# Two-layer gated-recurrence and attention kernel: stages moved to other slots, the first batch's chain on VectorE, weighted values in nine bursts, keys stored ahead of query loads

### What does this kernel compute?

```python
for batch in 8:                                   # x: 512 x 128, f32
    h  = layernorm(x)*(1+ca0) + sa0               # layer 0, recurrence
    u, z, g = split(rmsnorm(h) @ W_in + b_in)     # 32 channels each
    s_t = (1-dt_t)*s_{t-1} + dt_t*tanh(u W_x+b_x) # dt = sigmoid(z W_dt+b_dt)
    x  = x + ga0*(h + (s*sigmoid(g)) @ W_out + b_out)
    h  = layernorm(x)*(1+cb0) + sb0               # layer 0, feed-forward
    d  = shift(h) - h
    x  = x + gb0*sigmoid(mix_r(h,d) W_r)*(relu(mix_k(h,d) W_k)**2 W_v)
    h  = layernorm(x)*(1+ca1) + sa1               # layer 1, attention
    S  = causal(q k^T / sqrt(8)); p = exp(S - rowmax(S))
    x  = x + ga1*((p v)/(sum(p)+exp(bias)) @ Wo + bo)
    h  = layernorm(x)*(1+cb1) + sb1               # layer 1, feed-forward
    x  = x + gb1*ffn(h)
```

### What does the change do?

Twenty stages get other slot numbers. The filler counts of the first batch are lowered. Weighted values go in nine bursts, one in each of nine successive slots, of 256 columns for four heads, where there were five bursts in every second slot, four of them of 512 columns. For the first batch the scale and shift, the RMS sum and normalization, the small variance sums, the feed-forward difference and the second residual are made by VectorE; for the last batch the difference and the final residual. The key parts are stored before the query stacks are loaded, and in the first batch the key stores and loads are issued by ScalarE. A factor of the RMS norm moves into the weights.

```diff
-BURSTS = {3: 0, 5: 1, 7: 2, 9: 3, 11: 4}
-BURST_TILES = ((0,), (1, 7), (2, 6), (3, 5), (4,))
+BURSTS = (((0, 0, 256),), ((0, 256, 512),), ((1, 64, 320),), ((1, 320, 512), (7, 448, 512)),
+          ((2, 128, 384),), ((2, 384, 512), (6, 384, 512)), ((3, 192, 448),), ((3, 448, 512), (5, 320, 512)),
+          ((4, 256, 512),))
 NBURST = len(BURSTS)
+FIRST_BURST = 3
...
-T_STD0 = 7
-T_HAT0 = 12
-T_MOD = 25
-T_H = 29
-T_SQ = 33
-T_SUM = 35
+T_STD0 = 8
+T_HAT0 = 13
+T_MOD = 26
+T_H = 25
+T_SQ = 35
+T_SUM = 37
...
-T_GATE0 = 43
-T_UZG = 44
-T_SCAN = 46
+T_GATE0 = 39
+T_UZG = 46
+T_SCAN = 48
...
-T_LN1 = 55
-T_STD1 = 57
-T_HAT1 = 60
+T_LN1 = 56
+T_STD1 = 59
+T_HAT1 = 59
...
-T_V = 90
+T_V = 88
 T_STORE_Q = 85
-T_STACK_Q = 87
-T_STORE_K = 88
+T_STORE_K = 87
+T_STACK_Q = 88
 T_STACK_K = 92
-T_GATE1 = 104
-T_ROW = 106
-T_MAX = T_ROW + SLOTS
-T_COL = T_ROW + 2 * SLOTS
-T_PV = T_COL + SLOTS
-T_TURN = T_PV + SLOTS + 2
-T_LOAD_GB = 165
-T_OC = T_TURN + 2 * SLOTS + 5
-T_X3 = T_OC + 7
+T_GATE1 = 103
+T_ROW = 104
+T_MAX = 114
+T_COL = 123
+T_PV = 134
+T_TURN = 146
+T_LOAD_GB = 164
+T_OC = 171
+T_X3 = 179
...
-T_K1 = T_X3 + 15
-T_KV1 = T_X3 + 18
-T_OUT = T_X3 + 19
+T_K1 = 195
+T_KV1 = 197
+T_OUT = 198
...
-BUSY_FIRST = {T_UZG: 4, T_X1: 32, T_HC0: 36, T_R0: 28, T_K0: 5, T_KV0: 8, T_HC1: 42, T_Q: 6, T_K: 5, T_ROW: 84}
+BUSY_FIRST = {T_UZG: 4, T_X1: 30, T_HC0: 28, T_R0: 20, T_K0: 5, T_KV0: 8, T_HC1: 34, T_Q: 6, T_K: 5, T_ROW: 40}
...
+        def store_keys(eng, b, q):
+
+            parts_ready(eng, 1, b)
+            slot = 0
+            for part in range(PARTS):
+                m = PARTS - part
+                eng.dma_start(k_dram[q, slot:slot + m].rearrange("j d h l -> (d h) j l"),
+                              qk_part[:, 1, part].unsqueeze(1).broadcast_to([P, m, L]))\
+                    .then_inc(s["k_stored"], 16)
+                slot += m
...
-                if T == T_H:
-
+                if T == T_H and not first:
+
+                    if isinstance(b, int) and b == 1:
+                        pool.wait_ge(s["mix0_done"], 2)
...
-                    act.wait_ge(s["pv_step"], floor0(NBURST * (2 * b + g // 2 - 1) + k // 2 + 1))
+                    act.wait_ge(s["pv_step"], floor0(NBURST * (2 * b + g // 2 - 1) + min(2 * (k // 2 + 1), NBURST)))
...
+                if isinstance(b, int) and b == 0 and T == T_STORE_K:
+                    store_keys(act, b, q)
+                if isinstance(b, int) and b == 0 and T == T_STACK_K:
+                    stack_keys(act, b, q)
...
-            busy(36, pv_bank)
+            busy(14, col_bank[0])
...
-                pe.wait_ge(s["exp_done"], NU * (NG * b + 2 * h + 1) + min(2 * burst + 2, NU))
-                for i in BURST_TILES[burst]:
+                pe.wait_ge(s["exp_done"], NU * (NG * b + 2 * h + 1) + min(2 * (burst // 2) + 2, NU))
+                for i, lo, hi in BURSTS[burst]:
                     for j in range(4):
                         unit, c0 = PROB_AT[j % 2, i]
-                        mm = pe.matmul(pv_bank[32 * j:32 * (j + 1), HP * i:L], v_aug[:, q, i, 4 * h + j, :],
-                                       probs[:, j // 2, unit, c0:c0 + L - HP * i], start=(i == 0),
+                        c0 -= HP * i
+                        mm = pe.matmul(pv_bank[32 * j:32 * (j + 1), lo:hi], v_aug[:, q, i, 4 * h + j, :],
+                                       probs[:, j // 2, unit, c0 + lo:c0 + hi], start=(burst == 0),
                                        stop=(burst == NBURST - 1), skip_group_check=True)
                 mm.then_inc(s["pv_step"], 1)
...
-                if k in BURSTS:
-                    weigh(b, q, h, BURSTS[k])
+                if k is not None and FIRST_BURST <= k < FIRST_BURST + NBURST:
+                    weigh(b, q, h, k - FIRST_BURST)
...
+            dve.wait_ge(s["ln0_hat"], NT)
+            dve.wait_ge(s["mod_loaded"], 16)
+            nc.vector.tensor_tensor(x_hat[0][:, :, :], x_hat[0][:, :, :], over(mod[:, 0, 1]), ALU.mult)\
+                .then_inc(s["h_scaled"], 1)
+            dve.wait_ge(s["h_scaled"], 1)
+            nc.vector.tensor_tensor(h_tok[:, :, :], x_hat[0][:, :, :], over(mod[:, 0, 0]), ALU.add)\
+                .then_inc(s["h_done"], 1)
...
+            rms_sum(0)
...
+            nc.vector.tensor_tensor(h_norm[:, :, :], h_tok[:, :, :], along(h_rms[:, :]), ALU.mult)\
+                .then_inc(s["hn_done"], 1)
...
+                elif T == T_DIFF0 and first:
+                    diff(0, b)
+                elif T == T_DIFF1 and last:
+                    diff(1, b)
...
+                if T == T_X2 and first:
+                    dve.wait_ge(s["kv0_done"], b + 1)
+                    nc.vector.tensor_tensor(x2[:, :, :], x1[:, :, :], ffn_out[0][:, :, :], ALU.add)\
+                        .then_inc(s["x2_done"], 1)
+                if T == T_OUT and last:
+                    dve.wait_ge(s["kv1_done"], b + 1)
+                    nc.vector.tensor_tensor(x3[:, :, :], x3[:, :, :], ffn_out[1][:, :, :], ALU.add)\
+                        .then_inc(s["x4_done"], 1)
```

More of the change, by code:

```diff
@@ L35 @@
 RMS_EPS = 1e-8
-LOADS = 2 * (PARTS + 1)
 ROW_UNITS = (((0, 7, 0),), ((1, 7, 0),), ((0, 6, 0), (0, 0, 448)), ((1, 6, 0), (1, 0, 448)),
@@ L83 @@
 T_K = 81
-T_REST_Q = 81
+T_REST_Q = 80
 T_REST_K = 83
@@ L89 @@
 T_PART3_K = 86
-T_V = 90
+T_V = 88
 T_STORE_Q = 85
-T_STACK_Q = 87
-T_STORE_K = 88
+T_STORE_K = 87
+T_STACK_Q = 88
 T_STACK_K = 92
-T_GATE1 = 104
-T_ROW = 106
-T_MAX = T_ROW + SLOTS
-T_COL = T_ROW + 2 * SLOTS
-T_PV = T_COL + SLOTS
-T_TURN = T_PV + SLOTS + 2
-T_LOAD_GB = 165
-T_OC = T_TURN + 2 * SLOTS + 5
-T_X3 = T_OC + 7
[L104 to L111, removed]
-T_K1 = T_X3 + 15
-T_KV1 = T_X3 + 18
-T_OUT = T_X3 + 19
+T_GATE1 = 103
[7 more added lines that the diff above has]
+T_X3 = 179
+T_LN3 = 181
+T_STD3 = 183
+T_GATE2 = 189
+T_HAT3 = 185
+T_HC2 = 189
+T_DIFF1 = 190
+T_MIX1 = 192
+T_R1 = 194
+T_K1 = 195
+T_KV1 = 197
+T_OUT = 198
 assert T_OUT < PERIOD * DEPTH
-BUSY_FIRST = {T_UZG: 4, T_X1: 32, T_HC0: 36, T_R0: 28, T_K0: 5, T_KV0: 8, T_HC1: 42, T_Q: 6, T_K: 5, T_ROW: 84}
+BUSY_FIRST = {T_UZG: 4, T_X1: 30, T_HC0: 28, T_R0: 20, T_K0: 5, T_KV0: 8, T_HC1: 34, T_Q: 6, T_K: 5, T_ROW: 40}
 BUSY_LAST = {T_OC: 7, T_X3: 5, T_HC2: 36, T_R1: 28, T_K1: 5, T_KV1: 10}
@@ L241, in build @@
         ln2_stat ln2_mv ln2_rs ln2_hat ln3_stat ln3_mv ln3_rs ln3_hat
-        h_scaled h_done h_sq_done h_sum_done rms_step hn_done gh_done xh_done wog_done wg0_done
+        h_scaled h_done h_sq_done h_sum_done rms_done hn_done gh_done xh_done wog_done wg0_done
         hn_ps hn_copied uzg_ps g_done ut_done dt_done
@@ L246, in build @@
         hc1_ps hc1_done q_ps q_full k_ps k_full v_ps v_done
-        part1_done rest_done part2_done part3_done parts_stored stacks_loaded
+        part1_done rest_done part2_done part3_done q_stored k_stored q_stacks k_stacks
         gbo_done xbo_done wog1_done wg1_done
@@ L289, in half_at, with parts_ready, stack_keys @@
             return None, None
+        def parts_ready(eng, n, b):
+            for done in ("part1_done", "part2_done", "part3_done"):
+                eng.wait_ge(s[done], 2 * b + n + 1)
+                stand_alone(eng, b)
+        def store_keys(eng, b, q):
[7 more added lines that the diff above has]
+                slot += m
+        def stack_keys(eng, b, q):
+            eng.wait_ge(s["k_stored"], 16 * PARTS * (b + 1))
+            stand_alone(eng, b)
+            eng.wait_ge(s["k_stacks"], 16 * 2 * b)
+            stand_alone(eng, b)
+            eng.wait_ge(s["col_ready"], floor0(NU * NG * (b - 1)))
+            stand_alone(eng, b)
+            for half in range(2):
+                eng.dma_start(by_half(k_stack[HALF * half:HALF * (half + 1), q], half),
+                              k_dram[q].rearrange("j d (t s) l -> s (j d) t l", s=2)[half])\
+                    .then_inc(s["k_stacks"], 16)
         def blocks(t):
@@ L374, in stage @@
                     load(gb1[:, :], row, "gb1_loaded")
[L375 to L410, removed]
@@ new lines, in stage @@
+                first = isinstance(b, int) and b == 0
+                if T == T_STORE_Q:
+                    parts_ready(sp, 0, b)
+                    load(q_dram[q].rearrange("j d h l -> (d h) j l"), qk_part[:, 0], "q_stored")
+                elif T == T_STORE_K and not first:
+                    store_keys(sp, b, q)
+                elif T == T_STACK_Q:
+                    sp.wait_ge(s["q_stored"], 16 * (b + 1))
+                    stand_alone(sp, b)
+                    sp.wait_ge(s["q_stacks"], 16 * 2 * PARTS * b)
+                    stand_alone(sp, b)
+                    sp.wait_ge(s["col_ready"], floor0(NU * NG * (b - 1)))
+                    stand_alone(sp, b)
+                    for half in range(2):
+                        row = HALF * half
+                        for m in range(PARTS, 0, -1):
+                            load(q_stack[row:row + HD * m, q],
```

(84 more changed lines are left out.)

5 lines of the change are left out of this document (2 added, 3 removed).

### What does the profiler show before the change?

The page is one execution under the profiler, slowest core; times in us unless marked ns, Lnnn a source line. Parts: engine busy times, 40 slices in busy tenths (PEclk is TensorE's granted clock), DMA queues, the critical chain, the costliest instruction groups (busy, mean ns, idle before and its releaser), DMA issues.

```text
span 599.0 us, 15436 instructions
## 1 busy us (share of the span) xinstructions
PE 495.2 (83%) x5650; PEld 298.3 (50%) x5650; DVE 375.3 (63%) x1049; ACT 299.0 (50%) x525; POOL 239.7 (40%) x376
## 2 busy tenths in 40 slices
PE   7587448778798898889788988898989897899795
PEld 4476236354445454455445543555456453555454
DVE  5545434686737686688567785777587763867322
ACT  3222401364655456656375557555765573556621
POOL 2534641554434255526353635454444330310211
PEclk9699759678977799899898989899999997999999
DMA  4200260053006201530045003700170045000000
GB/s 126 69 19 0 66 141 1 19 134 66 14 19 141 54 25 36 130 65 25 12 94 127 25 1 89 140 25 2 51 161 2 3 95 116 3 25 4 2 23 19
DMA packets 40777, 32.50 MB, mean 54 GB/s; under 512 B 7157, under 2 KB 39414, under 8 KB 40702
## 3 DMA queue, kind: packets, MB, share of 16 engines
q1 hardware_dynamic: 38398, 30.76, 22.3%
q10 hardware_dynamic: 2304, 0.73, 0.5%
HBM read 19.43 MB, written 11.56 MB: 52 GB/s over the span
## 4 chain that ended last, share of the span: by engine, by line
PE 49%; DVE 26%; issue 11%; POOL 5%; ACT 4%; SPq 2%; DMA 1%; DVEq 1%; POOLq 0%; ACTq 0%
PE row_bank L795 9%; PE pv_bank L823 9%; DVE row_max L1062 7%; PE col_bank L810 6%; DVE stats L946 4%; DVE x_hat L957 4%; PE front L745 4%; PE pv_bank L753 3%; PE end L745 3%; POOL rstd L462 2%; PE front L739 2%; SPq L320 2%; PE end L913 2%; PE front L903 2%; PE front L907 2%
## 5 line engine op out<-in xcount | busy, mean ns | idle before, releaser
L1062 DVE TENSOR_REDUCE row_max<-row_bank 128x1 f32<-128x384 f32 (+3 forms) x448 | 183.5, 453 | 130.4 <-PE row_bank L783 130.0
L662 ACT ACTIVATE probs<-col_bank 128x512 f32<-128x512 f32 x288 | 167.3, 594 | 112.6 <-PE col_bank L783 109.2
L795 PE MATMUL row_bank<-k_stack,q_stack 96*64 96x512 bf16 (+7 forms) x1024 | 121.6, 310 | 38.6 <-DVE row_max L1062 32.4
L810 PE MATMUL col_bank<-q_stack,k_stack 102*64 102x512 bf16 (+7 forms) x1024 | 116.4, 299 | 8.8 <-DMA q_stack<-max_rows 5.6
L795 PEld LDWEIGHTS row_bank<-k_stack,q_stack 96*64 96x64 bf16 x1024 | 42.0, 113 | 117.4 <-DVE row_max L1062 69.9
L823 PE MATMUL pv_bank<-probs,v_aug 128*32 128x512 f32 (+7 forms) x1024 | 81.6, 426 | 0.0
L783 PE MATMUL row_bank<-mask_row,identb 128*64 128x128 bf16 (+1 forms) x576 | 65.0, 222 | 0.0
L783 PE MATMUL col_bank<-mask_col,identb 128*64 128x128 bf16 (+1 forms) x576 | 64.5, 221 | 0.0
L810 PEld LDWEIGHTS col_bank<-q_stack,k_stack 102*64 102x64 bf16 x1024 | 47.5, 115 | 21.9 <-ACT probs L662 7.3
L753 PE MATMUL pv_bank<-mask_row,identb 128*128 128x256 bf16 x334 | 43.4, 293 | 3.7 <-POOL max_wide L450 3.0
L823 PEld LDWEIGHTS pv_bank<-probs,v_aug 128*32 128x32 f32 x1024 | 25.3, 110 | 33.4 <-issue 25.8
(11 more groups left out here) (152 smaller groups left out, 748.1 us busy)
## 6 DMA issues: line engine op xcount, KB each, us to landing
k_stack<-k_parts SPq DMA_DIRECT2D x16, 384.0 KB
q_parts<-qk_part SPq DMA_DIRECT2D x8, 384.0 KB, 2.6
q_stack<-q_parts SPq DMA_DIRECT2D x16, 192.0 KB
k_parts<-qk_part SPq DMA_DIRECT2D x8, 384.0 KB, 3.7
mod<-mod_rows SPq DMA_DIRECT2D x8, 320.0 KB, 3.3
x_in<-in_L_attn_x SPq DMA_DIRECT2D x8, 256.0 KB, 2.8
q_stack<-q_parts SPq DMA_DIRECT2D x16, 128.0 KB
k_parts<-qk_part SPq DMA_DIRECT2D x8, 256.0 KB, 4.6
```

Source lines behind the costliest of these rows:

```text
L662: nc.scalar.activation(probs[:, g % 2, k], col_bank[(g + k) % 2][:, :], ACT.Exp)\
L795: pe.matmul(dst[HP * half:HP * (half + 1), c0:c0 + size], q_stack[0:KA, q, t, HP * i:HP * (i + 1)], k_stack[0:KA, q, 2 * t + half, 0:size] ...
L810: pe.matmul(dst[HP * half:HP * (half + 1), c0:c0 + size], k_stack[0:KB, q, 2 * t + half, HP * i:HP * (i + 1)], q_stack[0:KB, q, t, HP * i: ...
L1062: op = nc.vector.tensor_reduce(dst[:, pair, i:i + 1], src[:, c0:c0 + HP * (i + 1)], AX_X, ALU.max)
```

### How long did it take before?

| | |
|---|---|
| median of 3 runs | 603.15 us (602.33 to 605.15) |
| the profiled execution's own time | 600.83 us |
| its span on the core | 599.0 us |
| TensorE (matmul) busy | 495.2 us, 83% |
| VectorE (DVE) busy | 375.3 us, 63% |
| ScalarE (ACT) busy | 299.0 us, 50% |
| GpSimd (POOL) busy | 239.7 us, 40% |
| mean granted TensorE clock | 0.916 |

### What happened to the run time?

The edit saved 6.5% of the run time.

The changed kernel takes 560.35 us (median of 4, 558.25 to 563.05) against 602.74 us of the kernel before on the same chip: a ratio of 0.935 (95% interval 0.930 to 0.939), 42 us less. The prediction said 583 us, with 568 as its lower bound.

What follows compares the result with a forecast made beforehand. It took the first batch's serial start and the 455 us of attention, with engines handing over two score banks, as bounds. Start 11 to 13 us, end 4 and middle 4 us less gave 583 us, 568 to 597; faster 0.88.

Steps and rivals of the forecast that it cites:

- the attention's term: Attention, middle of the kernel: burst time added, against waits for row maxima won back; net 4 us less, very uncertain.
- The start: First batch's serial chain up to the first score: filler, first difference, key stores and VectorE work, 11 to 13 us less.
- less filler on TensorE: Start: filler matmuls stand on the chain of waits; 36 to 14 frees about 3.8 us, 84 to 40 about 5.7 us.
- a first difference without a delay of GpSimd: Start: GpSimd answered the first difference 2.78 us late; VectorE now makes it, counted as 2.8 us less.
- key stores ahead of the query loads: Start: key stores no longer wait behind six query loads; stacks land some 4 us sooner, so no wait replaces the filler.
- some VectorE work: Start: other VectorE work saves 1 to 3 us; four added whole-tile operations are charged 2 us.
- The price of the short bursts: Attention: 4.9 us of bursts per half before, 5.8 us after, about 13 us more over sixteen halves.
- the short bursts would win most of it back: Attention: one short burst in each slot should win back most of TensorE's 28.7 us wait for row maxima.
- The end: Last batch: the last difference and last sum move, two slots fewer between scores and output; 4 us less.
- The 2.48 us gap of the last difference: End: the last difference loses this gap in the chain of waits, within the 4 us taken there.
- two slots closer: End: two slots fewer between scores and output, within the 4 us taken there.
- The feared other side: Strongest opposite: added burst time stays exposed, shorter filler leaves first attention at the lower clock; about 609 us, slower 0.06.

### Why was the prediction wrong in size: the slot numbers carry most of the gain, and the short bursts lose time?

The changed kernel took 560.35 us against 602.74 before, 42 us less, where 20 us less were forecast. The direction was right. The main cause of the gain is the new slot numbers: with them alone put back to the old ones the kernel took 592.4 us, 32 us more than with them. The step that failed is the attention's term: it was put at 4 us less, won by the short bursts, and the slot numbers were put at nothing there. Measured, the attention took 27.2 us less, and all of that was lost again with the old slot numbers put back.

- **The start: more than forecast, and not by the terms of the sum.** The forecast was 11 to 13 us, from less filler on TensorE (3.8 and 5.7 us), a first difference without a delay of GpSimd (2.8 us), key stores ahead of the query loads, and some VectorE work. The first score came 17.0 us sooner (79.6 for 96.6 us). That the filler stood on the path was right: with the old filler counts put back the first score came 7.8 us later and the kernel took 569.1 us. The delay of GpSimd was misread: GpSimd had begun 0.08 us behind its input, and the 2.8 us, which hold a normalization, a turn and an activation, are there in both kernels (40.67 to 43.49 us and 37.39 to 40.16 us). What VectorE won there is 1.3 us, from the difference's start to the next product (2.86 us before, 1.53 after). And 6 us are again slot numbers, for which the sum had no term: with the old ones the first score came at 85.8 us, and with only the attention's old at 85.7. The score stage at slot 104 (24 within the period of 40) now precedes the second batch's first feed-forward product (slot 66, or 26) in TensorE's order, and at slot 106 it followed it. Without them the start gained 10.8 us, close to the forecast, but partly by luck, as its term of 2.8 us had nothing in it. The earlier key stores weren't tested alone.
- **The price of the short bursts: about right.** Nine bursts of 0.64 us for four of 1.07 and one of 0.64 were put at 13 us over sixteen halves. With the five long bursts put back into the changed kernel, the weighted values' matmuls took 12.3 us less during the attention, TensorE was 14.5 us less busy, and the kernel took 547.7 us, 12 us less. In the old kernel the nine short bursts made those matmuls 8.3 us longer.
- **That the short bursts would win most of it back: wrong, and the step that failed.** The prediction read the 28.7 us that TensorE waited for row maxima as the fault of long bursts in every second slot. Put alone into the old kernel, the nine bursts left that wait at 26.8 us, the stretch of the attention at 458.9 us (457.9 before) and the time at a ratio of 1.000 to 1.008. Taken out of the changed kernel, they left the wait at 14.1 us, where it was 14.4 with them.
- **What ends those waits is the slot numbers, and the traces point to where other work sits in VectorE's order.** From the first score to the last row maximum the change saved 27.2 us. With the same instructions at the old slot numbers all of it was gone (457.8 for 430.7 us): 16.5 us of it as idle time of TensorE (56.4 for 39.9), and 10.6 us as longer busy time, with a mean granted clock of 0.93 for 0.97. The wait for row maxima was back at 28.9 us. In the old order four layer-norm statistics and their aggregate lay between two groups of row maxima in one piece, and TensorE then stood still for 1.27 us; in the new order row maxima come between them, and its wait there was 0.50 us. Behind the recurrence's scan and behind the RMS sum the old order has waits of 1.6 us of the same kind.
- **The clock.** "TensorE: Matmul & The Clock Gate" of the Trainium skill says in its Part 1 that the throttled clock is the default and activity releases it. The attention with the new and with the old slot numbers agrees: TensorE idle for 39.9 us at a mean clock of 0.97, and for 56.4 us at 0.93. The sum of idle time doesn't settle the clock, however: with the old filler counts TensorE was idle for 37.7 us of the attention at 0.94, and with the five long bursts for 43.7 us at 0.98. So that the 10.6 us follow from the idle time is not shown.
- **The groups of numbers don't add up to the whole.** With only the front stages' numbers old the kernel took 572.0 us, with only those of the last layer's later stages 573.9 us, and with all the attention's numbers old, those among them, 594.0 and 600.9 us, as much as with the whole table old. Each time another wait grew: for a normalized tile 6.7 us, for the feed-forward's mixed input 9.7 us instead of 3.6, for row maxima 23.6 us instead of 14.4. The largest single group is the position of the scores, maxima, weighted values and turns: put back beside the last layer's later stages, it cost another 20 and 27 us. That the free slots of row and column scores no longer coincide, which looks like the design of the new numbers, is not it: putting the column scores back by one slot gave 554.6 us, and moving them ahead by one in the old table 596.0 us for 592.4.
- **The end: wrong by sign.** 4 us less were forecast; from the last row maximum to the end the change took 1.6 us more (46.1 for 44.5). The 2.48 us gap of the last difference was misread like that of the first: from the end of the reciprocal root to the difference it is 2.9 us in both kernels. Behind it the unchanged filler of 28 matmuls (3.22 us) holds TensorE, so the next product starts 3.52 us behind the turn in both (585.23 to 588.75 us, 543.27 to 546.79 us). Scores and output didn't come two slots closer either: from slot 106 to 199 it was 93 slots, from 104 to 198 it is 94. And the nine bursts lose there: with the five long ones the end takes 43.1 us.
- **The feared other side came in part.** The added burst time did stay exposed, by the 12 us above. Shorter filler was said to leave the first attention at a lower clock as well, and that did not come: with the old filler the clock over 100 us, from 20 us behind the first score, was 0.91, with the shorter one 0.96. The 609 us named for that side doesn't follow from its terms: 13 us of bursts on 603 are 616, or 612 with the end's 4 us off.

What stays open: how the 20 and 27 us of the scores' group divide among its numbers. And that VectorE's bunched work makes the whole of the 16.5 us is read from the waits and what lies ahead of them, not tested by moving a single layer norm.

### What carries over to other kernels?

In a static schedule with in-order engines, a stage's slot is a cost of its own: here 1.2 us of VectorE's side work between two steps of the main hand-off went with 1.27 us of waiting on TensorE, whose two banks were full. So list what stands between two reductions on that engine, in both orders, before pricing matmuls. A gap of "issue" in a chain of waits can hide work of other engines: look at the timeline in it before booking it as a gain. A wait for a reducer need not be cured on the producer's side; ask first what the reducer was doing. And test each part of a bundled change by itself: here the slot numbers were worth 32 us, and the short bursts cost 12.

### What did the runs show that was not expected?

Splitting a burst of four heads on separate column groups didn't halve it. In the chain of waits 512 columns took 1.00 us and 256 took 0.57, so by an estimate from these two each burst has about 2 x 0.57 - 1.00 = 0.14 us that doesn't depend on its columns. "TensorEngine Tiling (Array Packing)" of the Trainium skill, under Tiling Modes, says that changing the tiling mode drains the engine. The scores use 64-column tiles and the bursts 32-column ones, so more bursts mean more changes; no run here shows how much of the 0.14 us is that.

The gain of the new slot numbers has two parts of which only one is idle time: the same matmuls of the attention took 402.1 us of busy time at the old slot numbers, with a mean clock of 0.93, and 391.5 us at the new ones, with 0.97. Why the clock was higher is not shown.

Even the new numbers are not the best: the column scores put back by one slot made the changed kernel 0.8% faster (a ratio of 0.926 for 0.935).
